# Down product as one 512-column matmul over both weight parts, with two DVE adds, and batch 0 in halves of heads with its maxima turned on chip

**Profile.** One profiled execution on the slowest core, in us unless ns is written; L12 is line 12 of the kernel. 1 busy time (PEld: TensorE's weight loads), 2 busy tenths in 40 slices (PEclk: granted clock), 3 DMA queues, 4 the chain that ended last, 5 costly groups with the idle time before them and its releaser, 6 DMA issues.

```text
span 447.6 us, 10045 instructions
## 1 busy us (share of the span) xinstructions
PE 407.4 (91%) x3624; PEld 379.6 (85%) x3624; DVE 315.3 (70%) x872; ACT 183.6 (41%) x409; POOL 167.6 (37%) x274
## 2 busy tenths in 40 slices
PE   0667289979999999999999999999999999999797
PEld 0656279868999998999999999999999999999696
DVE  3664689959969786798479855987399757846242
ACT  3551125414554433643644454442543255334141
POOL 6540602113175303831444226431443065036154
PEclk9996669989999999999999999999999999999889
DMA  8589942931680193017320572019100100000000
GB/s 195 165 207 233 169 137 60 150 76 37 109 138 17 35 156 107 1 37 118 74 70 1 100 115 70 15 44 149 46 25 1 37 23 26 2 1 24 25 1 23
DMA packets 30380, 33.81 MB, mean 76 GB/s; under 512 B 2596, under 2 KB 25124, under 8 KB 30140
## 3 DMA queue, kind: packets, MB, share of 16 engines
q1 hardware_dynamic: 30332, 33.18, 35.4%
HBM read 23.21 MB, written 9.96 MB: 74 GB/s over the span
## 4 chain that ended last, share of the span: by engine, by line
PE 83%; DVE 6%; POOL 4%; DMA 3%; issue 2%; ACT 1%; SPq 1%; DVEq 0%; POOLq 0%
PE bank L712 44%; PE bank L815 17%; DVE nmax L606 3%; PE bank L800 3%; PE bank L778 3%; DMA KS<-parts_d 3%; PE bank L855 2%; PE bank L747 2%; PE bank L803 1%; PE bank L781 1%; PE bank L802 1%; PE bank L780 1%; PE bank L779 1%; PE bank L801 1%; POOL VB L483 1%
## 5 line engine op out<-in xcount | busy, mean ns | idle before, releaser
L815 PE MATMUL bank<-VB,PT 128*128 128x68 f32 x768 | 94.6, 275 | 0.4 <-issue 0.4
L815 PEld LDWEIGHTS bank<-VB,PT 128*128 128x128 f32 x768 | 90.2, 192 | 1.2 <-issue 0.6
L438 ACT ACTIVATE PT<-bank 128x384 f32<-128x384 f32 x128 | 55.5, 489 | 64.8 <-PE bank L803 50.0
L540 POOL TENSOR_TENSOR hid<-gsil,ups 128x256 f32<-128x256 f32 x64 | 46.9, 738 | 85.8 <-DVE ups L696 85.2
L712 PE MATMUL bank<-x_h,wgu_h 128*128 128x256 f32 x256 | 76.7, 300 | 0.0
L606 DVE TENSOR_REDUCE nmax<-bank 128x12 f32<-128x384 f32 x128 | 64.0, 552 | 15.1 <-PE bank L781 15.0
L712 PE MATMUL bank<-x_l,wgu_h 128*128 128x256 f32 x256 | 73.4, 287 | 0.0
L712 PE MATMUL bank<-x_h,wgu_l 128*128 128x256 f32 x256 | 73.3, 286 | 0.0
L694 DVE SCALAR_TENSOR_TENSOR gsil<-th,bank 128x256 f32<-128x256 f32 x64 | 26.8, 418 | 51.8 <-ACT th L466 50.7
L712 PEld LDWEIGHTS bank<-x_h,wgu_h 128*128 128x128 f32 x256 | 49.9, 195 | 6.9 <-issue 6.7
L617 DVE TENSOR_TENSOR oblk<-bank,linv 128x192 f32<-128x192 f32 x128 | 54.1, 501 | 2.2
(11 more groups left out here) (120 smaller groups left out, 944.7 us busy)
## 6 DMA issues: line engine op xcount, KB each, us to landing
parts_d<-parts SPq DMA_DIRECT2D x16, 384.0 KB, 3.1
KS<-parts_d SPq DMA_DIRECT2D x48, 128.0 KB, 7.5
QS<-parts_d SPq DMA_DIRECT2D x8, 384.0 KB, 5.3
x_sb<-x SPq DMA_DIRECT2D x8, 256.0 KB, 4.3
xres<-x SPq DMA_DIRECT2D x8, 256.0 KB, 2.9
raw<-wgu SPq DMA_DIRECT2D x8, 256.0 KB, 3.5
QS<-parts_d SPq DMA_DIRECT2D x8, 256.0 KB, 7.2
out<-x SPq DMA_DIRECT2D x16, 128.0 KB, 1.8
```

Source lines behind the costliest of these rows:

```text
L438: nc.scalar.activation(PT[k % 2][:, h % 2, :], bank_of("B", b, h)[:, 0:SC], ACT.Exp, scale=SCALE)\
L540: nc.gpsimd.tensor_tensor(hid[k % 2][:, :], gsil[k % 2][:, :], ups[k % 2][:, :], ALU.mult)\
L815: last = pe.matmul(o[:, dst:dst + PW], PT[k % 2][:, n, src:src + P], v[:, t, 2 * k + n, :], start=True, stop=True)
```

**Timings so far.**

- time, median of 3 runs: 447.69 us (445.48 to 452.79)
- profiled execution, its time: 449.41 us
- span of the profile: 447.6 us
- PE busy: 407.4 us (91%), 3624 matmuls
- DVE busy: 315.3 us (70%)
- ACT / POOL busy: 183.6 us (41%) / 167.6 us (37%)
- DVE operation on 128x256 of a PSUM bank (L694), mean: 418 ns
- chain that ended last: PE 83%, DVE 6%, POOL 4%, DMA 3%

**Computes.**

```python
x = x + attn(layernorm(x), Wq, Wk, Wv, Wo)          # x: 8 x 256 x 256
x = x + moe(layernorm(x), router_gate, expert_gate_up, expert_down)

# attn: 16 heads of 16 dims, keys in blocks of 32; softmax over each block by itself
scores = einsum('bhsd,bhjkd->bhsjk', q, kb) * 0.25  # masked where key > query in the own block
w = softmax(scores, axis=-1) * (block <= own block)
out = einsum('bhsjk,bhjkd->bhsd', w, vb) / (sum(w) + 1e-6)

# moe: 8 experts, top 2 by softmax(hs @ router_gate.T), scores renormalised
h = up * silu(gate)                                  # gate, up: even and odd columns of x @ expert_gate_up[e]
out[token] += score * (h @ expert_down[e])           # 128 -> 256
```

**Patch.**

- **Down product.** The high and low parts of the down weights lie in one tile, and each bank holds one tile of 128 tokens: one matmul of 512 columns makes hidden-high x both weight parts (high in columns 0 to 255, low in 256 to 511), and one of 256 columns adds hidden-low x weight-high. The product takes two banks rather than one. The one-row matmul that cleared the bank goes. DVE adds the two halves in two operations for each token tile.
- **Router.** The tokens are now the stationary operand: eight matmuls of 16 columns put both parts side by side, and DVE adds them; the ScalarE copy (lS) and the two float32 matmuls that added the parts (lt) go.
- **Batch 0.** q, k, their splits, their stores and loads run in two halves of eight heads; GpSimd splits the maxima of each half of the heads; TensorE transposes them per head (mh) and ScalarE copies them straight into the query stack (mc), with no trip through DRAM.
- All orders of stages and the list of banks are new.

```diff
 PE_ORDER = """
-    xT0 q0 k0 v0 xT1 q1 k1 v1 xT2 q2 k2 xT3 A0.0-7 mT0 xT4 A1.0-7 B0.0-2 PV0.0-2 B0.3-4 mT1 PV0.3 B0.5-6 PV0.4
-    B0.7 PV0.5-7 v2 xT5 B1.0 oT0 q3 PV1.0 wo0 B1.1 A2.0 k3 A2.1 PV1.1 A2.2-3 x2T0 A2.4 B1.2 A2.5 PV1.2 A2.6 rt0
+    xT0 q0.0 k0.0 q0.1 k0.1 v0 xT1 q1 k1 v1 xT2 q2 A0.0-4 k2 A0.5-7 mh0.0-1 B0.0-2 mh0.2 PV0.0-1 B0.3-4 PV0.2
+    B0.5 PV0.3-5 mh0.3 A1.0-2 xT3 A1.3-4 B0.6 A1.5 B0.7 A1.6 PV0.6 A1.7 PV0.7 v2 mT1 oT0 q3 wo0 A2.0-2 k3 A2.3
...
-    dn6.4-7 sT7 sb7.0 gu7.0-1 sb7.1 gu7.2-3 sb7.2 gu7.4-5 sb7.3 gu7.6-7 dn7.0-7
+    oT7 gu6.2-3 wo7 gu6.4-7 x2T7 dn6.0-2 rt7 dn6.3-7 sT7 sb7.0-3 gu7.0-3 dn7.0 gu7.4 dn7.1 gu7.5 dn7.2 gu7.6-7
+    dn7.3-7
 SP_ORDER = """
-    xres0 w0.0 xload1 w0.1-2 xload2 w0.3 qP0 w0.4 kP0 w0.5 xload3 w0.6 stack0 qP1 kP1 w0.7-8 xload4 stack1
-    w0.9-10 mS0 qP2 kP2 xload5 w0.11-12 mS1 xload6 stack2 qP3 xres1 kP3 mS2 stack3 xload7 qP4 xres2 kP4 stack4
+    xres0 xload1 w0.0-2 xload2 w0.3 qP0.0 kP0.0 w0.4 qP0.1 kP0.1 w0.5 stack0.0 stack0.1 qP1 xload3 w0.6-7 kP1
+    w0.8 stack1 xload4 qP2 kP2 stack2 mS1 w0.9-10 xload5 qP3 xres1 w0.11-12 kP3 stack3 mS2 xload6 xres2 qP4 kP4
...
                 if stage == "dx":
-                    bank = bank_of("dn", b)
+                    bank = bank_of("dn", b, k)
                     dve.wait_ge(ready["dn"], at(b, NE, NE))
                     dve.wait_ge(x1_done, at(b, TT, TT))
-                    nc.vector.tensor_tensor(x1[b % 2][:, k, :], bank[:, H * k:H * (k + 1)], x1[b % 2][:, k, :], ALU.add)\
+                    nc.vector.tensor_tensor(x1[b % 2][:, k, :], bank[:, 0:H], x1[b % 2][:, k, :], ALU.add)\
+                        .then_inc(first_added, 1)
+                    dve.wait_ge(first_added, at(b, TT, k + 1))
+                    nc.vector.tensor_tensor(x1[b % 2][:, k, :], bank[:, H:2 * H], x1[b % 2][:, k, :], ALU.add)\
                         .then_inc(drained["dn"], 1)
...
+                if stage == "mh":
+                    pe.wait_ge(m_low, k // 2 + 1)
+                    bb = bank[:, :].bitcast(BF16)
+                    for n in range(4):
+                        for t in range(TT):
+                            m = mpart[:, 1 - t, :, :].rearrange("p a (c h) -> p (a c) h", h=NH)
+                            last = pe.transpose(bb[0:MAX_ROWS, S * n + P * t:S * n + P * (t + 1)], m[:, :, 4 * k + n],
+                                                ident_b)
+                    last.then_inc(ready["mh"], 1)
...
+                if stage == "mc":
+                    bank = bank_of("mh", b, k)[:, :].bitcast(BF16)
+                    act.wait_ge(ready["mh"], k + 1)
+                    nc.scalar.copy(QS[0][DOT_ROWS:STACK, 4 * k:4 * k + 4, :],
+                                   bank[0:MAX_ROWS, :].rearrange("r (h s) -> r h s", h=4)).then_inc(drained["mh"], 1)
...
-                    for n in range(2 * KT):
-                        last = pe.matmul(bank[0:2 * NE, 0:S], wr_parts[:, n // 2, :, :].rearrange("p a e -> p (a e)"),
-                                         (x2_h, x2_l)[n % 2][:, n // 2, :], start=(n == 0), stop=(n == 2 * KT - 1))
+                    for t in range(TT):
+                        for n in range(2 * KT):
+                            last = pe.matmul(bank[:, 2 * NE * t:2 * NE * (t + 1)],
+                                             (x2_h, x2_l)[n % 2][:, n // 2, P * t:P * (t + 1)],
+                                             wr_parts[:, n // 2, :, :].rearrange("p a e -> p (a e)"),
+                                             start=(n == 0), stop=(n == 2 * KT - 1))
                     last.then_inc(ready["rt"], 1)
-                if stage == "lt":
...
                 if stage == "dn":
-                    if k == 0:
-                        pe.matmul(bank[:, :], sel[0:1, 1, :], sel[0:1, 2:6, :].rearrange("r e n -> r (e n)"),
-                                  start=True, stop=False)
                     pe.wait_ge(hid_lo, at(b, NE, k + 1))
                     for t in range(TT):
-                        last = three_products(bank[:, H * t:H * (t + 1)],
-                                              lambda a, e: (hid_h, hid_l)[a][:, e, P * t:P * (t + 1)],
-                                              lambda a, e: (wdn_h, wdn_l)[a][:, e, :], (k,), False,
-                                              k == NE - 1 and t == TT - 1)
+                        bank = bank_of("dn", b, t)
+                        if k == 0:
+                            wait_until_free("dn", b, t)
+                        if k == NE - 1:
+                            pe.matmul(bank[:, 0:H], hid_l[:, k, P * t:P * (t + 1)], wdn_h[:, k, :], start=False, stop=False)
+                        last = pe.matmul(bank[:, :], hid_h[:, k, P * t:P * (t + 1)], wdn_s[:, :, k, :],
+                                         start=k == 0, stop=k == NE - 1)
+                        if k < NE - 1:
+                            last = pe.matmul(bank[:, 0:H], hid_l[:, k, P * t:P * (t + 1)], wdn_h[:, k, :],
+                                             start=False, stop=False)
                     last.then_inc(ready["dn"], 1)
```

More of the change, by code:

```diff
@@ new lines @@
+    ex0.1 mc0.2 ex0.2 kS2 ex0.3 w0.9-10 ex0.4-5 mc0.3 ex0.6-7 xS3 vS2 mS1 oS0 qS3 kS3 w0.11-12 x2S0 ex1.0-3
+    w0.13 top0 w0.14 ex1.4-6 sS0 bS0.0-2 ex1.7 bS0.3 th0.0-1 mS2 th0.2-3 oS1 hs0.0-1 th0.4-5 hs0.2-3 th0.6 hs0.4
+    th0.7 hs0.5 xS4 vS3 ex2.0 x2S1 ex2.1 hs0.6-7 qS4 ex2.2 top1 ex2.3-4 sS1 bS1.0-1 ex2.5 kS4 ex2.6 bS1.2 ex2.7
+    bS1.3 th1.0-1 mS3 oS2 hs1.0-1 th1.2-3 hs1.2-3 th1.4-5 hs1.4 th1.6 hs1.5 th1.7 hs1.6 vS4 hs1.7 ex3.0-1 x2S2
+    ex3.2-3 xS5 top2 qS5 ex3.4 kS5 sS2 bS2.0-1 ex3.5 bS2.2 ex3.6-7 bS2.3 th2.0-1 oS3 mS4 hs2.0-1 th2.2-3 hs2.2-3
@@ new lines @@
+    th2.4-5 hs2.4 th2.6 hs2.5 th2.7 vS5 x2S3 ex4.0-1 xS6 hs2.6-7 ex4.2 top3 qS6 sS3 bS3.0 ex4.3-4 bS3.1 ex4.5
+    kS6 ex4.6 bS3.2 ex4.7 bS3.3 th3.0-1 mS5 th3.2 oS4 hs3.0-1 th3.3-4 hs3.2-3 th3.5 hs3.4 th3.6 hs3.5 th3.7
+    hs3.6 vS6 x2S4 ex5.0-1 xS7 hs3.7 qS7 top4 ex5.2-3 kS7 sS4 bS4.0 ex5.4 bS4.1 ex5.5-6 bS4.2 ex5.7 bS4.3
+    th4.0-1 oS5 mS6 hs4.0-1 th4.2-3 hs4.2-3 th4.4-5 hs4.4 th4.6-7 hs4.5-6 ex6.0 x2S5 ex6.1 hs4.7 ex6.2-4 top5
+    ex6.5 sS5 bS5.0-3 th5.0 ex6.6 th5.1 ex6.7 hs5.0 th5.2 mS7 th5.3 oS6 hs5.1-2 th5.4-5 hs5.3-4 th5.6 hs5.5 vS7
@@ L96 @@
[L96 removed]
+    z0.0 ln0 ln1 z0.1 qP0.0 kP0.0 qP0.1 kP0.1 ln2 qP1 kP1 ms0.0 ms0.1 ln3 qP2 kP2 ms1 ln4 qP3 res0 kP3 top0 ms2
+    hp0.0-1 ln5 hl0.0-1 hp0.2-3 hl0.2-3 hp0.4-5 hl0.4 res1 hp0.6 hl0.5 ln6 hp0.7 hl0.6-7 qP4 top1 kP4 ms3
+    hp1.0-1 hl1.0-1 hp1.2-3 hl1.2-3 hp1.4 hl1.4 hp1.5-6 hl1.5-6 hp1.7 res2 hl1.7 top2 qP5 kP5 ms4 hp2.0-1
+    hl2.0-1 ln7 hp2.2-3 hl2.2-3 hp2.4 hl2.4 hp2.5 hl2.5 res3 hp2.6-7 hl2.6-7 top3 qP6 kP6 ms5 hp3.0-1 hl3.0-1
@@ L110 @@
-    tr7 dx6.0 tp7 dx6.1 gd7.0-7 dx7.0-1
+    ln0 nx0 w0.0-1 xS0 ln1 w0.2 qS0.0 nx1 w0.3 kS0.0 qS0.1 kS0.1 w0.4 xS1 ln2 w0.5 nx2 w0.6 qS1 kS1 xS2 w0.7
+    am0.0-7 ln3 w0.8 qS2 nx3 o0.0-1 kS2 o0.2-4 am1.0-5 o0.5 am1.6-7 o0.6-7 xS3 w0.9-10 oS0 ln4 qS3 nx4 res0
+    am2.0-1 nm0 am2.2-4 x2S0 kS3 w0.11-12 tr0 o1.0-1 tp0 o1.2-3 am2.5 w0.13 o1.4 am2.6 w0.14 o1.5 am2.7 o1.6-7
+    gd0.0-1 ln5 gd0.2 oS1 gd0.3 nx5 gd0.4-5 res1 gd0.6-7 ln6 nm1 xS4 am3.0 x2S1 qS4 tr1 o2.0 am3.1 tp1 o2.1
+    am3.2-3 o2.2-3 am3.4-5 kS4 o2.4-5 am3.6-7 o2.6-7 gd1.0-1 dx0.0-1 oS2 gd1.2-7 res2 am4.0 nm2 am4.1 x2S2 o3.0
@@ new lines @@
+    tr2 o3.1 xS5 am4.2 tp2 o3.2 qS5 o3.3 am4.3 kS5 o3.4 am4.4 nx6 am4.5 o3.5 am4.6 o3.6 am4.7 o3.7 gd2.0-1
+    dx1.0-1 oS3 ln7 gd2.2-5 res3 gd2.6-7 nm3 x2S3 nx7 tr3 xS6 tp3 am5.0 o4.0 qS6 am5.1 o4.1 am5.2 o4.2 am5.3
+    o4.3 am5.4 kS6 o4.4 am5.5-6 dx2.0-1 am5.7 o4.5-7 gd3.0-2 oS4 gd3.3-4 res4 gd3.5 nm4 gd3.6-7 x2S4 xS7 tr4
+    o5.0 qS7 am6.0-1 tp4 o5.1 am6.2 kS7 o5.2-3 am6.3 o5.4 am6.4-5 o5.5 am6.6 o5.6 am6.7 o5.7 gd4.0-1 dx3.0-1 oS5
+    gd4.2-4 res5 gd4.5-6 nm5 gd4.7 x2S5 o6.0 am7.0 o6.1 am7.1 tr5 am7.2-3 tp5 am7.4 o6.2-3 am7.5 o6.4-5 am7.6
@@ new lines @@
+    A4.1 B3.0-1 dn1.3 x2T2 PV3.0 B3.2 rt2 PV3.1 B3.3 xT5 PV3.2 A4.2 PV3.3 dn1.4 q5 B3.4 k5 sT2 A4.3 PV3.4
+    sb2.0-1 dn1.5 B3.5 A4.4 sb2.2 dn1.6 B3.6 A4.5 PV3.5 B3.7 A4.6 PV3.6 A4.7 sb2.3 PV3.7 gu2.0-1 dn1.7 oT3 mT4
+    gu2.2-3 wo3 gu2.4-7 v5 dn2.0 B4.0-1 x2T3 dn2.1-2 xT6 rt3 PV4.0 B4.2 PV4.1 A5.0 q6 A5.1 sT3 dn2.3-4 sb3.0
+    PV4.2 B4.3 A5.2 dn2.5 B4.4 A5.3 sb3.1 dn2.6 B4.5 PV4.3 A5.4 k6 B4.6 PV4.4 A5.5 sb3.2 dn2.7 B4.7 A5.6 PV4.5
+    A5.7 PV4.6 sb3.3 PV4.7 gu3.0-1 mT5 gu3.2 oT4 gu3.3-4 wo4 gu3.5-7 v6 x2T4 dn3.0-1 B5.0-1 dn3.2 xT7 dn3.3 rt4
@@ new lines @@
+    PV5.0 q7 B5.2 PV5.1 A6.0-1 PV5.2 B5.3 k7 A6.2 sT4 dn3.4 PV5.3 sb4.0 B5.4 sb4.1 dn3.5 A6.3 B5.5 PV5.4 A6.4
+    B5.6 sb4.2 dn3.6 A6.5 PV5.5 B5.7 A6.6 PV5.6 A6.7 sb4.3 PV5.7 gu4.0-1 dn3.7 oT5 mT6 gu4.2-3 wo5 gu4.4-7
+    dn4.0-1 B6.0 x2T5 B6.1-2 PV6.0 rt5 A7.0 PV6.1 dn4.2 A7.1 B6.3 PV6.2 A7.2 B6.4 dn4.3-4 A7.3 PV6.3 A7.4 B6.5
+    dn4.5 PV6.4 sT5 A7.5 PV6.5 sb5.0-1 dn4.6 sb5.2-3 gu5.0 A7.6 B6.6 dn4.7 gu5.1 A7.7 B6.7 PV6.6-7 gu5.2 mT7
```

(144 more changed lines are left out.)

143 lines of the change are left out of this document (46 added, 97 removed), and 12 rows, old and new, of the table BANKS.

**Estimate beforehand.** It took TensorE's issued work to bound 120 to about 400 us, and a chain of transfers, maxima and waits the start. 447.7 - 6 (steady) - 9 (start) + 1 (bare DVE) = about 434 us, between 426 and 444.

**Effect.** Run time went down by 3.5%.

| | before | after |
|---|---|---|
| time, median | 446.77 us (445.48 to 452.79, 4 runs) | 430.52 us (428.8 to 432.95, 4 runs) |
| profiled execution, its time / span | 449.41 / 447.6 us | 431.69 / 429.9 us |
| PE busy / idle in the span | 407.4 / 40.2 us | 397.6 / 32.3 us |
| DVE busy | 315.3 us | 329.0 us |
| first gate-and-up matmul of batch 0 starts at | 119.9 us | 107.9 us |

The ratio is 0.965, with a 95% interval of 0.9576 to 0.9723: the change saves 3.5%, some 16 us. Every ratio here compares fast executions alone: some executions of a kernel are over 1.5% slower than its fastest, like the one of 452.79 us in the table. The last three rows split the two profiled spans by starts and ends of matmuls: of their difference of 17.7 us, 12.1 us lie before batch 0's first expert, 6.7 us between it and the last down product, and 1.1 us are lost behind it.

A forecast was written before the change was run, and what follows sets the result against it.

The forecast's parts named there:

- The start: Before 120 us TensorE idles some 34 us on a chain of transfers, maxima and waits; 9 us of it counted as saved.
- everything waited 12.33 us for that load: Start: everything waited 12.33 us from 81.03 us on the load of batch 2's stack, which begins when B0 ends.
- the halves of the stack: Start: batch 0's first maxima need only half of the stack, their 8.23 us of DVE cut in two; no separate saving given.
- the missing trip: Start: B0 follows batch 0's maxima at once, without the trip through DRAM, and ends earlier; no separate saving given.
- The steady part: From 120 to about 400 us TensorE never stops, so only what it issues counts; about 6 us saved.
- The 512-column matmul: Down product: one of about 0.227 us replaces two of 0.123 us, saving 0.019 us, times 128 gives 2.4 us.
- The clearing matmuls: Down product: the clearing matmuls go, 8 x about 0.2 us, put at 1.8 us saved.
- The router: Loses a pair of 0.54 us per batch; eight 16-column matmuls cost little more than four long ones: about 2 us saved.
- DVE's additions: DVE gains 16 additions of about 0.42 us, mostly hidden, about 1 us of it bare at the very end.
- The way to a loss: Steady part: TensorE waits for banks, 2 us per batch; with only 3 us start gain, about 454 us. No separate chance given.

**Why the prediction was right, and where its terms were off.**

**Main cause.** The larger part of the gain comes from one combination: batch 0's maxima stay on chip, and the orders use it by running B0, stage B of batch 0, at once, in a stretch in which TensorE used to wait, with batch 1's scores still in their old place. A table of the four combinations, as ratios to the kernel before (old down product in all; the new orders include the new router, the halved q and k, and two banks for the down product):

| | maxima through DRAM | maxima on chip |
|---|---|---|
| old orders | 1.000 | 1.0007 (0.9976 to 1.0039) |
| new orders | 1.0104 (1.0062 to 1.0146) | 0.9802 (0.9744 to 0.9859) |

Neither part does anything good alone; together they give 2%, 8.8 us. (The lower left one also waits for the whole of batch 0's stack, which by itself measured 0.9655 against 0.965.) In the complete changed kernel, putting the trip back alone took the time from 0.965 to 0.9947 of the kernel before, 13.3 us, with TensorE busy 1.46 of the 20 us from 40 to 60 us. Some 5 us of that may come from the trip itself, which now goes out right behind the loads of batch 1's stack and took 9.0 us from issue to issue, where it took 3.9 us in the kernel before. Which parts of the new orders are needed was not tried one by one. The new down product is the other part: without it the changed kernel is at 0.9802, 6.8 us more, with intervals that leave it between some 3 and 11 us. (That 8.8 and 6.8 us make the 15.6 us of the whole change is so by construction.)

**The start: predicted 9 us, measured 12.1 us** up to batch 0's first gate-and-up matmul (119.9 to 107.9 us) in one profile of each kernel. The prediction was that B0, which follows at once on maxima made in two halves and without the trip, ends earlier, and that the load of batch 2's stack begins with it. So it came: B0 ends at 64.2 instead of 77.2 us, the load of batch 2's stack is issued at 64.34 instead of 77.30 us, batch 2's scores start at 77.3 instead of 93.4 us, and TensorE's idle time up to the first expert falls from 34.2 to 24.4 us. The size depends on the executions: the kernel before with its maxima on chip, as fast as the one before, reached its first expert at 116.1 us, and the changed kernel with the whole stack awaited, as fast as the changed one, at 105.3 us. Between them the differences run from 8.2 to 14.6 us, so the predicted 9 us are within what the traces allow, and 12.1 us do not refute them. The prediction took less than the 13 us by which the load moved, because it counted on the transfers and DVE to hold the work back; that is not shown, as batch 2's scores moved by 16.1 us and what came after depends on the clock. It also said that everything waited 12.33 us for that load; TensorE had other work for most of it and stood idle for 3.1 us. One link has no measured share: it put the halves of the stack first. With the first scores held until the whole stack was there, the time stayed the same (0.9655 against 0.965, with an interval of some 3 us to either side of each), so a share of 2 or 3 us stays possible. And it treated the missing trip as a saving of its own, which it is not: in the kernel before, TensorE ran batch 1's scores until 65 us, longer than the trip lasted, and on-chip maxima alone changed nothing.

**The steady part: predicted 6 us, measured 6.7 us** from the first gate-and-up matmul to the last down product (324.7 to 318.0 us), but with terms that were mis-sized.
- The 512-column matmul was to save 19 ns each, 2.4 us in all. From start to start it takes 235 ns (median) and not 227, and the two that it replaces 119 ns each and not 123: it saves 4 ns each, 0.5 us. The step that failed was to add the difference of two busy times, of which one belonged to a bfloat16 matmul of one row, to a distance that held the stalls of the stage's beginning. The Trainium skill, "TensorE: Matmul & The Clock Gate", section "Wait — 56ns, not 53.3ns?", has a fixed cost of only about 2.5 ns per matmul beside its columns at the full clock; by that rule joining two matmuls can hardly save more than that. The medians here are longer than its rule gives (109 and 216 ns), and they decide; they agree in that a second 256 columns in the same matmul cost 116 ns, nearly what a matmul of their own costs (119 ns).
- The clearing matmuls were priced at 0.2 us each, which makes 1.6 us and not the 1.8 us of the sum. Their distance to the next is 315 ns, 2.5 us in all: the larger part of what the new down product saves on TensorE. Why both tiles can begin without one: the Trainium skill, "PSUM — Partial Sum Buffer", section "The four PSUM rules", says that the first matmul of an accumulation clears the written-bits of its whole bank. So of two token tiles in one bank only one can have its first matmul marked so, as the mark of the second would clear the bits of the first; with one tile in each bank both can. The trace shows only that no clearing instruction is left; no run here shows the bits.
- The router was to save 2 us. Its eight 16-column matmuls take 0.87 us for a batch, some 0.11 us each, as long as ones of 68 columns; the pair that went and the four long ones took 1.01 us. Summed over the batches 8.25 us became 6.92: 1.3 us.
- These sum to 0.5 + 2.5 + 1.3 = 4.3 of the 6.7 us. Some 2.2 us more are clock, which the prediction did not have at all: in the kernel before the first 24 gate-and-up matmuls of the last batch take 5.27 us, in the same chain others take 3.07 us. Of this the larger part may belong to the one execution: with the whole stack awaited, or with the trip put back, kernels with the same stages there had a fall of the clock in the last batch and took 319.6 and 320.1 us, which makes the saving 5.1 and 4.6 us. So the predicted 6 us came out near the measured 6.7 with the help of a term it did not have.

**DVE's additions: predicted 1 us bare at the end, measured 1.1 us** (3.0 to 4.1 us behind the last down product). The other additions cost nothing that shows, though DVE went from 315.3 to 329.0 us busy.

**The way to a loss** was that the second bank of the down product makes TensorE wait, 2 us per batch. That did not happen. From 120 to 400 us TensorE is idle 1.7 us in all (280.00 busy before, 278.29 after), and the trace puts its waits down to DVE, which makes the normalised input of a batch's attention and its low part, and none of them to a bank; with the old down product, which leaves DVE one addition fewer for each tile, it is the same 1.7 us.

**What stays open.** With the old down product back, the time rises by 6.8 us, but its profiled execution only by 3.4 us: 3.7 us are distances of matmuls and 1.5 us a fall of the clock, the DVE additions take off 1.1 us, and an earlier first expert 1.2 us. The remaining 3 us are about the width of the intervals; no run separates them. Nor was the new router undone by itself: its 1.3 us are read from the trace.

**What to carry to other kernels.**

A transfer that something else hides is worth nothing until the order is changed so that it would be seen; measure a removed wait together with the order that uses it, and the same order with the wait, since the fit of the two can be worth more than either. When a stage is pulled forward, look at what it pushes back, and try it between the pieces of the stage that it passes: the one put whole ahead of batch 1's scores made the kernel 2.9% slower, while the changed kernel, which differs from that one in more than this, has the two interleaved. One profile is one execution: two kernels of the same speed reached their first expert 3.8 us apart. And price a matmul by its distance to the next of its own kind in a full stretch, median over many, not by its busy time; two of 256 columns joined to one of 512 saved 4 ns.

**What the runs showed of the hardware that was not expected.**

The granted clock near the end differs between kernels in which TensorE is idle for the same time there. While the last batch's router scores are made, it is idle for 0.8 and 0.5 us in the changed kernel (404.98 to 405.79 and 406.07 to 406.61 us), for 0.7 and 0.5 us with the old down product, and for 0.8 and 0.5 us with the whole stack awaited. Behind it the first shows

```profile
404.00:408.00 4.00, 2.64 (x19) 1.83 (x18) 2.06 (x7) 1.34 (x4) 0.83 (x4) 1.00 0.19 65
408.00:412.00 4.00, 4.00 (x36) 4.00 (x35) 1.51 (x4) 2.25 (x6) 0.88 (x2) 1.00 0.00 0
```

the second 0.88 from 408 to 412 us and 0.70 from 412 to 416 us, and the third

```profile
404.00:408.00 4.00, 3.82 (x25) 3.54 (x26) 0.50 (x2) 2.48 (x6) 0.00 (x0) 0.76 0.19 66
```

The kernel before, idle there for 2.4 and 0.5 us (419.06 to 421.49 and 421.86 to 422.40 us), and the one with its maxima on chip alone, idle for as long 3.8 us earlier (415.28 to 417.70 and 418.07 to 418.62 us), show the same fall:

```profile
420.00:424.00 4.00, 1.97 (x9) 1.35 (x10) 0.52 (x3) 0.95 (x2) 0.83 (x4) 0.64 0.19 66
424.00:428.00 4.00, 4.00 (x21) 4.00 (x20) 0.76 (x2) 0.44 (x2) 0.73 (x1) 0.51 0.00 0
```

and

```profile
416.00:420.00 4.00, 1.76 (x8) 1.13 (x9) 0.70 (x4) 0.95 (x2) 0.83 (x4) 0.71 0.19 66
420.00:424.00 4.00, 4.00 (x21) 4.00 (x21) 0.76 (x2) 0.38 (x1) 0.60 (x1) 0.50 0.00 0
```

About 0.5 is the lower of the two levels, 1.2 GHz, and 1.00 the upper, 2.4 GHz; an average between them means that the clock changed within the stretch. In the three profiles with the old orders, idle for 2.4 us, the first 24 gate-and-up matmuls of the last batch take 5.1 us from the start of the first to that of the last. In four of the five with the new orders, idle for 0.7 or 0.8 us, they take 4.1 to 4.3 us, and in the fifth, the changed kernel, 2.8 us. So the deeper fall came in all three profiles with the longer idle time, while the missing fall of the changed kernel seems to be a matter of its one profiled execution: the kernel with the whole stack awaited has the same stages there and fell. A fall costs 1.5 to 2.2 us here.
